# A product-key memory kernel with another order of VectorE's work beside its chunks

### What is the reference?

```python
def _pk(x, Wq_pk, pk_keys):
    q = (x @ Wq_pk).reshape(b, n, P, HEADS, DIM_KEY).transpose(2, 0, 1, 3, 4)
    sim = jnp.einsum('pbnhd,pkhd->pbnhk', q, pk_keys)
    scores, idx = jax.lax.top_k(sim, PK_TOPK)                # 16 of 64, on each of two sides
    index = (idx[0][..., :, None] + idx[1][..., None, :] * NUM_KEYS).reshape(b, n, HEADS, 256)
    score = (scores[0][..., :, None] + scores[1][..., None, :]).reshape(b, n, HEADS, 256)
    final_scores, pk_idx = jax.lax.top_k(score, FINAL_TOPK)  # 16 of 256 cells
    return jax.nn.softmax(final_scores), jnp.take_along_axis(index, pk_idx, axis=-1)

kv_scores, indices = _pk(x, Wq_pk, pk_keys)
k = jnp.einsum('bnhk,bnhkd->bnhd', kv_scores, keys_table[indices + offsets])
v = jnp.einsum('bnhk,bnhkd->bnhd', kv_scores, values_table[indices + offsets])
sim = jnp.where(causal, jnp.einsum('bihd,bjhd->bhij', q, k), neg)
out = jnp.einsum('bhij,bjhd->bhid', softmax(sim), v)         # 8 heads, 512 keys
return out.transpose(0, 2, 1, 3).reshape(b, n, 512) @ Wo
```

### Which lines change?

`CHOOSE` is the chunk at which a block's choice begins. Before, one piece came at every chunk, then the block's nine searches, one a chunk, then the block was settled. Now two pieces come in three chunks, a block is settled 27 chunks after it began, and the searches are a function of their own: those of block 0 at every second chunk from 49, those of blocks 1 to 3 three in four chunks from 132 to 166 (166 is chunk 6 beside the next row). `settle` leaves the last step, the addition that gives the table rows, to a new `list_rows`. The codes and chosen positions of the four blocks get a buffer each (the codes in F16 in place of F32). Heads began every 3.25 chunks; now every 3, 3.5, 4 and 5 chunks in the four blocks. Some other steps move by a few chunks.

```diff
-CHOICES = 17 + 3 * G
-KEEP = 14
-CHOOSE = [KEEP + 6 + (CHOICES + 2) * b for b in range(NB)]
-TURN = CHOOSE[-1] + CHOICES + 2
+CHOICES, SEARCH = 17, 3 * G
+KEEP = 15
+CHOOSE = [KEEP + 6 + 27 * b for b in range(NB)]
+CHOICE = {CHOOSE[b] + 3 * n // 2: [] for b in range(NB) for n in range(CHOICES)}
+for b in range(NB):
+    for n in range(CHOICES):
+        CHOICE[CHOOSE[b] + 3 * n // 2].append((b, n))
+SETTLE = [CHOOSE[b] + 27 for b in range(NB)]
+LOOK_UP = {(b, n): 49 + 2 * n if b == 0 else 132 + (SEARCH * (b - 1) + n) * 4 // 3
+           for b in range(NB) for n in range(SEARCH)}
+LISTED = [LOOK_UP[b, SEARCH - 1] + 1 for b in range(NB)]
+TURN = SETTLE[-1] + 2
...
-PAIR = [TURN + 4, STEPS - 6, 28, 60, 90]
+PAIR = [TURN + 4, STEPS - 5, 28, 60, 90]
...
-KEYS = [49, 85, 119, STEPS + 7]
-VALUES = [42, 80, 110, 143, STEPS + 10]
+KEYS = [57, 87, 123, STEPS + 7]
+VALUES = [48, 77, 109, 142, STEPS + 11]
...
-QUERY = [145, 147, 149, 151]
-SUMS, REPAIR = STEPS + 4, STEPS + 13
-HANDED = STEPS + 14
+QUERY = [138, 140, 144, 146]
+SUMS, REPAIR = STEPS + 4, STEPS + 14
+HANDED = STEPS + 15
...
-AT = {WRAP + 13 * s // 4: s for s in range(ATTEND + 6)}
+SPACE = [6, 7, 8, 10, 6]
+AT = {WRAP + (H * sum(SPACE[:s // H]) + s % H * SPACE[s // H]) // 2: s for s in range(ATTEND + 6)}
...
-        cand_code = sb("cand_code", [P, NB, NC_])
+        codes = sb("codes", [P, NB, NB, NC_], F16)
...
-        best_atf = sb("best_atf", [P, NB, TOP], F16)
+        best_atf = sb("best_atf", [P, NB, NB, TOP], F16)
...
-                        if more and c == CHOOSE[b] + 16 + 3 * g:
+                        if more and c == LOOK_UP[b, 3 * g]:
                             widen_codes(k.plus(1), b, g)
-                    if more and c == CHOOSE[b] + 20:
+                    if more and c == SETTLE[b] - 2:
                         weights(k.plus(1), b)
...
-                elif n >= 17:
-                    g, m = divmod(n - 17, 3)
...
+            def look_up(k, b, n, repaired=None):
+
+                g, m = divmod(n, 3)
...
+            def list_rows(k, b):
+
                 drain()
                 tt(rows[:, k.odd, b], best_code[:, 0:G].rearrange("x h s -> x (h s)"),
                    head_base[:].rearrange("x h s -> x (h s)"), ALU.add).then_inc(c_rows, 1)
...
-                for b in range(NB):
-                    if more and c == CHOOSE[b] + CHOICES:
-                        settle(k.plus(1), b)
-                    if more and 0 <= c - CHOOSE[b] < CHOICES:
-                        choose(k.plus(1), b, c - CHOOSE[b])
+                if more:
+                    for b, n in CHOICE.get(c, []):
+                        choose(k.plus(1), b, n)
+                    for b in range(NB):
+                        if c == SETTLE[b]:
+                            settle(k.plus(1), b)
+                        for n in range(SEARCH):
+                            if c == LOOK_UP[b, n]:
+                                look_up(k.plus(1), b, n)
+                        if c == LISTED[b]:
+                            list_rows(k.plus(1), b)
```

More of the change, by code:

```diff
@@ L1031, in widen_codes @@
                     act.wait_ge(c_wide_used, k.count(GROUPS, b * G + g))
-                nc.scalar.copy(code_wide[:, 0:NC_], cand_code[:, g, :].unsqueeze(2).to_broadcast([P, NC_, TOP])
+                nc.scalar.copy(code_wide[:, 0:NC_], codes[:, b, g, :].unsqueeze(2).to_broadcast([P, NC_, TOP])
                                ).then_inc(c_wide, 1)
@@ L1375, in choose @@
                 first, coded, nc_ = (0, D, G) if repaired is None else (H - NB, H - NB, NB)
+                b = 0 if b is None else b
                 heads, rowed = slice(first, H), slice(coded, H)
@@ L1413, in choose @@
                     nh = H - first if n == 9 else nc_
-                    out_, in_ = (cand[:, heads], top[:, :, heads]) if n == 9 else (cand_code[:, 0:nc_], code[:, :, 0:nc_])
+                    out_, in_ = (cand[:, heads], top[:, :, heads]) if n == 9 else (codes[:, b, 0:nc_], code[:, :, 0:nc_])
                     for i0, ni, nj in CELLS:
@@ L1444, in choose @@
                     drain()
-                    nc.vector.tensor_copy(best_atf[:, 0:nc_], best_at[:, 0:nc_])
+                    nc.vector.tensor_copy(best_atf[:, b, 0:nc_], best_at[:, 0:nc_])
                 elif n == 15 and repaired is None:
@@ L1456, in choose @@
                        ALU.subtract).then_inc(c_best if repaired is None else r_best, 1)
-                elif n >= 17:
-                    g, m = divmod(n - 17, 3)
-                    halve = lambda n: tt(onehot[:, 0:n], onehot[:, 0:n], onehot[:, n:2 * n], ALU.add)
-                    if m == 0:
-                        drain()
[L1462 to L1473, removed]
-                        drain()
[L1475 to L1482, removed]
@@ new lines, in look_up @@
+            def look_up(k, b, n, repaired=None):
+                g, m = divmod(n, 3)
+                halve = lambda n: tt(onehot[:, 0:n], onehot[:, 0:n], onehot[:, n:2 * n], ALU.add)
+                if m == 0:
+                    drain()
+                    tt(onehot[:], best_atf[:, b, g, :].unsqueeze(1).to_broadcast([P, NCP, TOP]), cell_no[:],
+                       ALU.is_equal)
+                elif m == 1:
+                    if repaired is None:
+                        drain()
+                        dve.wait_ge(c_wide, k.count(GROUPS, b * G + g + 1))
+                        tt(onehot[:], onehot[:], code_wide[:], ALU.mult).then_inc(c_wide_used, 1)
+                    else:
+                        nc.vector.tensor_copy(code_wide[:, 0:NC_],
+                                              codes[:, b, g, :].unsqueeze(2).to_broadcast([P, NC_, TOP]))
+                        drain()
+                        tt(onehot[:], onehot[:], code_wide[:], ALU.mult)
+                    drain()
+                    halve(NCP // 2)
+                else:
+                    drain()
+                    halve(NCP // 4)
+                    drain()
+                    halve(NCP // 8)
+                    drain()
+                    red(best_code[:, g, :], onehot[:, 0:NCP // 8].rearrange("x c s -> x s c"), AX.X, ALU.add)
@@ L1494, in settle @@
                 nc.vector.tensor_copy(turn_in[:, b, E + D:E + AUG], weight_sum[:, 0:D])
+                if b == NB - 1:
+                    drain().then_inc(c_settled, 1)
+            def list_rows(k, b):
                 drain()
@@ L1497, in settle @@
                    head_base[:].rearrange("x h s -> x (h s)"), ALU.add).then_inc(c_rows, 1)
-                if b == NB - 1:
-                    drain().then_inc(c_settled, 1)
             def add_up(k, n, t):
@@ L1561, in repair_head @@
                 dve.nop(nofuse=True)
-                for part in range(17 + 3 * NB):
-                    choose(None, None, part, repaired=hd)
+                for piece in range(CHOICES):
+                    choose(None, None, piece, repaired=hd)
+                for piece in range(3 * NB):
+                    look_up(None, 0, piece, repaired=hd)
                 drain()
@@ L1671, in _ @@
                 settle(Row(0), b)
+                for n in range(SEARCH):
+                    look_up(Row(0), b, n)
+                list_rows(Row(0), b)
             for hd in range(EARLY):
```

### What does the profiler show before the change?

One profiled execution on the slowest core, in us unless ns is written; L12 is line 12 of the kernel. 1 busy time (PEld: TensorE's weight loads), 2 busy tenths in 40 slices (PEclk: granted clock), 3 DMA queues, 4 the chain that ended last, 5 costly groups with the idle time before them and its releaser, 6 DMA issues.

```text
span 10991.8 us, 172201 instructions
## 1 busy us (share of the span) xinstructions
PE 9212.6 (84%) x31892; PEld 4619.1 (42%) x31892; DVE 8746.1 (80%) x31482; ACT 6892.6 (63%) x16396; POOL 7092.6 (65%) x6264
## 2 busy tenths in 40 slices
PE   3564798888888898888889888988988888998499
PEld 3452344444444444444444444444444444444145
DVE  6535888888888888888888888888888888888573
ACT  1112666666667676666767677766767676776374
POOL 2002777777767676776777676777777676766573
PEclk6555999999999999999999999999999999999797
DMA  1002555555555554555555555555555555555352
GB/s 45 19 0 52 132 122 120 120 123 123 122 123 121 121 127 115 123 121 122 123 122 125 121 124 122 124 121 117 123 120 127 121 124 120 122 120 120 73 130 60
DMA packets 755324, 1210.91 MB, mean 110 GB/s; under 512 B 154544, under 2 KB 552048, under 8 KB 754000
## 3 DMA queue, kind: packets, MB, share of 16 engines
q1 hardware_dynamic: 527696, 777.11, 30.0%
q0 software_dynamic: 198656, 407.24, 16.5%
q10 hardware_dynamic: 27648, 12.60, 0.5%
HBM read 1124.78 MB, written 71.63 MB: 109 GB/s over the span
## 4 chain that ended last, share of the span: by engine, by line
DVE 44%; PE 29%; DVEq 12%; issue 9%; ACT 3%; POOL 1%; DMA 1%; ACTq 0%; SPq 0%; POOLq 0%
PE ps L768 12%; DVE arena L1526 10%; PE ps L752 4%; DVE arena L1367 4%; DVE arena L1509 3%; DVEq L1477 3%; DVE neg_max L1612 2%; DVE top L1399 2%; DVE arena L1507 2%; PE ps L812 2%; DVEq L1461 2%; PE ps L706 2%; DVE cand_rest L1367 2%; DVE onehot L1468 2%; DVEq L1466 2%
## 5 line engine op out<-in xcount | busy, mean ns | idle before, releaser
L549 POOL DMA_INDIRECT arena<-keysvals,rows x6144 | 6949.9, 1131 | 3346.7 <-issue 2299.9
L768 PE MATMUL ps<-arena,table 128*128 128x512 f32 x10240 | 5491.3, 618 | 24.9 <-issue 11.6
L1058 ACT ACTIVATE arena<-ps 128x512 f32<-128x512 f32 x5120 | 3066.6, 600 | 2043.2 <-PE ps L752 2017.0
L1526 DVE SCALAR_TENSOR_TENSOR arena<-arena 128x1024 f32<-128x1024 f32 x2560 | 3106.0, 1219 | 641.1 <-ACT arena L1058 496.0
L1069 ACT ACTIVATE arena<-arena,weight 128x128 f32<-128x128 f32 x6144 | 2702.1, 503 | 161.3 <-DVE arena L1509 106.7
L768 PEld LDWEIGHTS ps<-arena,table 128*128 128x128 f32 x10240 | 2026.8, 200 | 1015.9 <-issue 826.1
L752 PE MATMUL ps<-cells,pick 120*128 120x512 bf16 x5120 | 2030.9, 397 | 229.1 <-ACT arena L1058 162.6
L812 PE MATMUL ps<-arena 64*128 64x128 f32 (+3 forms) x2048 | 864.0, 504 | 476.9 <-ACT arena L1093 465.8
L752 PEld LDWEIGHTS ps<-cells,pick 120*128 120x128 bf16 x5120 | 562.0, 110 | 1358.9 <-issue 1344.3
L837 PEld LDWEIGHTS ps<-arena 128*128 128x128 f32 x5120 | 778.7, 202 | 533.5 <-issue 533.5
L1093 ACT ACTIVATE arena<-ps,neg_max 128x128 f32<-128x128 f32 (+3 forms) x1024 | 529.1, 517 | 515.2 <-DVE neg_max L1612 465.0
(11 more groups left out here) (202 smaller groups left out, 8524.5 us busy)
## 6 DMA issues: line engine op xcount, KB each, us to landing
table<-tables SPq DMA_DIRECT2D x640, 512.0 KB
cells<-split_i SPq DMA_DIRECT2D x320, 768.0 KB
arena<-keysvals,rows POOLq DMA_INDIRECT x6144
cells<-split_j SPq DMA_DIRECT2D x960, 64.0 KB
rsum_wide<-rsums SPq DMA_DIRECT2D x160, 256.0 KB
split_i<-parts SPq DMA_DIRECT2D x320, 96.0 KB
split_j<-parts SPq DMA_DIRECT2D x160, 192.0 KB
arena<-x SPq DMA_DIRECT2D x32, 512.0 KB, 3.8
```

What stands on the lines that cost most here:

```text
L549: pool.indirect_dma_start(gathered[:, n % SLOTS, s, :], None, keysvals[:, :], bass.IndirectOffsetOnAxis(ap=rows[:, k.odd, b, at:at + 1], a ...
L768: nc.tensor.matmul(ps[:, bank, :], table[:, n % 2, c % PIECE, :], ring[:, c // SEL % RING, c % SEL, :], start=(c % CH == 0), stop=(c % CH ...
L1058: nc.scalar.activation(ring[:, c // SEL % RING, c % SEL, :], ps[:, U + c % 2, :], ACT.Exp).then_inc(c_expo, 1)
L1526: nc.vector.scalar_tensor_tensor(out=e, in0=e, scalar=1.0, in1=e, op0=ALU.is_ge, op1=ALU.mult, accum_out=dense_sum[:, m:m + 1]).then_inc(c ...
```

### How fast was the old version?

| what | value |
|---|---|
| time, median of 3 (lowest to highest) | 10987.08 us (10979.34 to 10991.93) |
| the profiled execution's own time, its span | 10993.62 us, 10991.8 us |
| busy: TensorE, VectorE, ScalarE, GpSimd | 9212.6, 8746.1, 6892.6, 7092.6 us |
| mean granted TensorE clock (share of full) | 0.903 |
| start of the sum check of the first and last of 32 rows | 1339.3 us, 10862.0 us |
| the chain that ended last: VectorE, TensorE, VectorE's sequencer, issue | 44%, 29%, 12%, 9% |

### What did the forecast say?

The prediction took VectorE to bound the middle of a row and TensorE its late part; half of TensorE's head wait, 7.4 us a row, plus clock less late loss, made 7.5 us x 31 = 230 us off 10987: 10755 us, range 10560 to 10960.

### Did it help?

Run time went down by 2.3%.

The changed kernel takes 10730.97 us (median of 4 runs, 10728.85 to 10743.61) where the kernel before, timed with it, takes 10988.76 us. The ratio is 0.9769, with a 95% interval of 0.9752 to 0.9786: 257.8 us less.

What follows compares the result with a forecast made beforehand.

Steps and rivals of the forecast that it cites:

- The forecast's sum: Whole loop: 7.5 us a row gained over 31 rows, 230 us, taken from 10987 to give about 10755 us.
- VectorE bounds the middle of a row, TensorE its end, and VectorE work goes from one to the other: Mid-row VectorE busy 25.89 and 26.96 of 30 us; late, TensorE 29.74 and VectorE 18.09; VectorE work moves late.
- VectorE is crowded by the choice where TensorE's clock is 0.77: Mid-row, while choosing: VectorE busy 25.89 of 30 us, TensorE only 23.29, at a granted clock of 0.77.
- About 28 us of searches leave the crowded stretch, half of TensorE's wait for a head's exponential is gained: Three blocks' searches go to chunks 132 to 166; of some 14.8 us waiting a row, 7.4 us is gained.
- Spreading the pieces of the choice only moves them: In each block's choice: it costs the same, only its pieces are spread; no work is removed.
- Late in the row as much is lost as a little more clock gives, and the net is 7.5 us a row: Beside 7.4 us a row gained, a little for clock and as much lost late; 7.5 us x 31 = 230 us.
- The 59 us that it gives to 35 late chunks: Late stretch: 35 chunks, about 59 us, leave VectorE room for 23 us, while 28 us of searches come in.
- The rival: 10 us a row lost late against 7 gained: Row's end: late searches fill VectorE before dense heads and sum check; about 11080 us; slower by over 0.2% given 0.15.

### Why the prediction came out right, and where its reasons were not

The time was forecast at 10755 us, and 10731 us were measured. The measured outcome has two causes, shown by runs. First, moving one transpose on TensorE from chunk 42 to 48, behind VectorE's finishing of a dense head (one of the five heads that the chunks go through), takes 101 us off the kernel before by itself (10982 to 10880 us). Second, searches late in the row and a choice spread over its block take 160 us together (10874 to 10714 us, all else the same), while late searches alone cost 64 us and a spread choice alone changes 4 us. The forecast's sum has only the second, so that its number came so near is partly luck.

- *VectorE bounds the middle of a row, TensorE its end, and VectorE work goes from one to the other.* This held in the pace: chunks 23 to 133 became 22.1 us a row shorter, the rest 14.3 longer, and VectorE's work stayed the same (8736.3 for 8746.1 us). VectorE's share of the chain that ended last fell from 44% to 29% and TensorE's rose from 29% to 43%, but such shares don't measure the gain: with the choice compact and the rest as changed they were 36% and 39%, at 10958 us.
- *VectorE is crowded by the choice where TensorE's clock is 0.77.* This reading failed in part. In that window (chunks 33 to 47), which holds mostly the searches of block 0, TensorE waits nearly 5 us for one thing, the values of a dense head that VectorE finishes behind those searches, and then runs at a clock of 0.50 for 13 us. The prediction passed over the small moves, and one of them removed this.
- *About 28 us of searches leave the crowded stretch, half of TensorE's wait for a head's exponential is gained.* The wait fell from 458.7 to 279.8 us in the loop, 179 / 31 = 5.8 us a row, for 7.4 forecast. That was near in size, but it was no net gain: TensorE's wait to score the next chunk, for ScalarE's exponentials, rose from 162.0 to 310.9 us in the same loop, so the two together fell by 30 us. Nor had the heads' new spacing the part in it that I gave it: with the heads at 3.25 chunks again the kernel took 10714 us, and from 1400 to 10400 us this wait was 240.7 us, for 268.3 with the new spacing and 444.3 before.
- *Spreading the pieces of the choice only moves them.* It was treated as neutral, and it decides whether the move of the searches pays. With the choice compact and all else as in the change, the kernel took 10958 us, 227 us more. Without late searches spreading changed nothing clear of noise (10870 for 10874 us).
- *Late in the row as much is lost as a little more clock gives, and the net is 7.5 us a row.* The net was 7.7 us, but both terms were mis-sized: 22.1 us gained in the crowded stretch and 14.3 us given back in the rest. Two errors met, and some 3 of the 7.7 us are the moved transpose, if it is worth here what it was in the kernel before (101 us over 31 rows); the sum doesn't have it. The 59 us that it gives to 35 late chunks come from no row; at the pace of chunks 133 to 163 (45.2 us for 30) they were 53.
- *The rival: 10 us a row lost late against 7 gained.* Its loss came, and more of it. It was the gain that was larger.

How the 160 us divide stays open. Beside late searches with a compact choice (10938 us), the kernel with both (10714 us) has 110 us less wait for the heads' exponentials (350.2 to 240.7 us), 59 us less of the values' transposes behind VectorE's output addition, with which they share a buffer (120.0 to 60.8 us), and 5.3 us a row less at half clock. Each order puts such collisions elsewhere, and no run took one away alone. So it isn't shown that late searches or a spread choice could not pay alone with the transposes at other chunks, nor that the moved transpose still matters in the changed kernel, where the searches of block 0 no longer stand ahead of it. That the spaced heads cost anything isn't shown either: 10731 and 10714 us differ by 17, and the intervals of the two ratios overlap.

### What carries over to other kernels?

When each engine executes a fixed list in order, look for a wait that comes once in each turn of the loop at one place, and for the half-clock stretch behind it; putting the waiting instruction a few steps later can be worth much of what a large reordering is, as here 101 us for one number beside 160. Try parts of a reordering together and apart: here late work paid only with what stays behind spread into the room that it left. One wait that shrinks is no gain until the others are read too. A net that comes out right is no proof of its terms; read the pace of each stretch.

### What did the runs show of the hardware that was not expected?

A wait of 4.8 us left a slower TensorE behind it: it got 0.50 of its clock, the lower of its two levels, for the next 13 us, and a pair of table matmuls took 1.91 us in place of 1.02. Moving the instruction that waited took 90.1 us of idle time and 29.5 us of busy time off TensorE for the same 31892 matmuls, so the clock was about a quarter of what the wait cost.

After the last row, too, the clock makes a difference. From the last threshold instruction on, where no choice and no search is left and of the change only a few last steps stand a chunk later, the kernel before took 131.2 us and the changed one 121.9; windows there show clocks of 0.57 and 0.52 before, 0.59 and 0.66 after. So some 9 of the 261 us between the two spans lie there, with 118.4 us at half clock before and 90.7 after. Which of the two lengths a kernel gets doesn't follow the order of VectorE's work: with the choice compact and the rest as changed it was 132.9 us, 122.7 of them at half clock, though the steps there are those of the changed kernel.
